# Three convolution taps of the first attention: from diagonal matmuls on TensorE to fused multiply-adds on VectorE

**Trace summary.** One profiled execution on the slowest core, in us unless ns is written; L12 is line 12 of the kernel. 1 busy time (PEld: TensorE's weight loads), 2 busy tenths in 40 slices (PEclk: granted clock), 3 DMA queues, 4 the chain that ended last, 5 costly groups with the idle time before them and its releaser, 6 DMA issues. The chain is left out here.

```text
span 2577.6 us, 23636 instructions
## 1 busy us (share of the span) xinstructions
PE 2040.8 (79%) x7192; PEld 949.6 (37%) x7192; DVE 1960.6 (76%) x2598; ACT 1230.9 (48%) x1813; POOL 952.9 (37%) x522
## 2 busy tenths in 40 slices
PE   6886798867988679885798867988689885898858
PEld 2351243512535124451344413434144441434414
DVE  5769867698676976769767697676976779767796
ACT  4237552375514755147541575415744157431674
POOL 3225613156131651407414074040840418304182
PEclk9998899988999889998899978999889998899988
DMA  3002010020100201002010110101101011010110
GB/s 114 0 1 66 1 34 1 0 66 1 34 1 5 61 1 34 1 21 45 1 34 1 33 33 1 34 0 41 25 0 34 0 41 25 1 34 0 41 25 17
DMA packets 36220, 58.45 MB, mean 23 GB/s; under 512 B 7200, under 2 KB 26912, under 8 KB 36064
## 3 DMA queue, kind: packets, MB, share of 16 engines
q1 hardware_dynamic: 36064, 56.60, 8.7%
HBM read 14.64 MB, written 8.39 MB: 9 GB/s over the span
## 5 line engine op out<-in xcount | busy, mean ns | idle before, releaser
L569 POOL TENSOR_TENSOR arena<-arena 128x1024 f32<-128x1024 f32 x208 | 485.5, 2356 | 307.0 <-DVE arena L1181 285.3
L556 POOL TENSOR_TENSOR arena<-arena 128x1024 f32<-128x1024 f32 x96 | 225.6, 2353 | 625.1 <-DVE arena L978 500.0
L1582 PE MATMUL PS<-arena,phasesum 128*32 128x512 f32 x832 | 357.5, 731 | 22.8 <-ACT arena L775 22.8
L1181 DVE TENSOR_TENSOR_SCAN arena<-PS,arena 128x1024 f32<-128x1024 f32 x144 | 321.2, 2271 | 0.0
L877 DVE TENSOR_TENSOR arena<-arena 128x1024 f32<-128x1024 f32 x168 | 203.0, 1236 | 74.3 <-ACT arena L627 64.5
L596 ACT ACTIVATE h<-xs,neg_mr,rstd 128x256 f32<-128x256 f32 x192 | 99.7, 589 | 319.6 <-DVE neg_mr L859 319.6
L530 POOL TENSOR_TENSOR veps<-mv,eps 128x4 f32<-128x4 f32 x66 | 13.1, 199 | 586.3 <-DVE mv L852 586.3
L1563 PE MATMUL PS<-arena,repof 96*128 96x512 bf16 x128 | 49.1, 473 | 225.5 <-DVE arena L1181 207.7
L1318 PE MATMUL PS<-arena,headsum 128*32 128x512 f32 x672 | 196.4, 632 | 39.1 <-DVE arena L877 29.1
L738 ACT ACTIVATE PS<-arena,theta 128x1024 int32<-128x1024 f32 x128 | 142.8, 1116 | 155.2 <-DVE arena L1121 155.2
L1281 PE MATMUL PS<-hT,wqkv 128*128 128x512 f32 x384 | 180.7, 610 | 3.8 <-ACT arena L627 2.2
(11 more groups left out here) (177 smaller groups left out, 3906.8 us busy)
## 6 DMA issues: line engine op xcount, KB each, us to landing
arena<-arena SPq DMA_DIRECT2D x256, 128.0 KB, 2.4
x_in<-in_x_dram SPq DMA_DIRECT2D x9, 1024.0 KB, 6.4
out_dram<-arena SPq DMA_DIRECT2D x8, 1024.0 KB, 5.3
wqkv<-in_Wqkv_dram SPq DMA_DIRECT2D x1, 768.0 KB, 6.8
kernelof<-const_kernelof_dram SPq DMA_DIRECT2D x1, 512.0 KB, 6.1
xs<-in_W_in_q_dram SPq DMA_DIRECT2D x1, 512.0 KB, 8.4
mask<-const_mask_dram SPq DMA_DIRECT2D x1, 384.0 KB, 5.9
arena<-const_spread_dram SPq DMA_DIRECT2D x1, 384.0 KB, 6.4
```

Of the source, the lines that this page charges most:

```text
L556: pool.tensor_tensor(prods[:, u % NPROD], prods[:, u % NPROD], prods[:, (u - 1) % NPROD], ALU.add)\
L569: pool.tensor_tensor(g[:, part], g[:, part], qpT[:, q], ALU.mult).then_inc(done, 1)
L1181: dve.tensor_tensor_scan(g[:, a], flat, trig_ring[n % 3][:, a], 0.0, ALU.mult, ALU.add)\
L1582: mm = pe.matmul(PS[a:a + 32, 6 + hf], phasesum[:], num_ring[n % NNUM][:, part, HALF * hf:HALF * hf + HALF], start=(mh == 0 and part == 0) ...
```

**Timings so far.**

- median of 3 runs: 2579.95 us (2578.24 to 2583.32)
- profiled execution: 2579.37 us, span 2577.6 us
- TensorE matmul busy: 2040.8 us, 79%
- VectorE busy: 1960.6 us, 76%
- ScalarE busy: 1230.9 us, 48%
- GpSimd busy: 952.9 us, 37%
- TensorE granted clock, mean: 0.914 of full speed

**Reference program.**

```python
offsets = concatenate([0], 2 ** arange(n_pow))        # 0, 1, 2, 4, ..., 512
kg, vg = kh[:, :, posc], vh[:, :, posc]               # posc = max(pos - offset, 0)
w = softmax(where(valid, einsum(q, kg) / sqrt(d), -inf))
tele = einsum('bhsk,bhskd->bhsd', w, vg)
conv = conv_general_dilated(vpad, conv_w, feature_group_count=c)   # KCONV = 7
low = fq @ kv / (z + 1e-6)
h = (tele + conv + low) @ Wo
```

**Patch.**

`tap` moves from the TensorE program to the VectorE program. After the first product of groups 0, 1 and 2 of each half, VectorE waits for that product's own write, then adds the tap's weight times the shifted values to it in place, in one `scalar_tensor_tensor` for each of the two channel tiles. The GpSimd add (or `own_add`) of that group waits for a new semaphore `wv_tap`. The diagonal weights and their preparation go, and the PSUM sum is started by the first `accumulate`.

```diff
-        tap_w = sb("tap_w", [P, NTAP, NC, P])
...
+        wv_tap = sem("wv_tap", 2 * NTAP)
...
                             pool.wait_ge(wv_prod, nth(seq, wv_prod, u + 1))
+                            if a == 0 and g < NTAP:
+                                pool.wait_ge(wv_tap, nth(seq, wv_tap, NTAP * hf + g + 1))
...
                         dve.wait_ge(wv_prod, nth(seq, wv_prod, u + 1))
+                        if g < NTAP:
+                            dve.wait_ge(wv_tap, nth(seq, wv_tap, NTAP * hf + g + 1))
...
+                def tap(hf, n):
+
+                    u = 12 * hf + 3 * n
+                    dst = prods[:, u % NPROD]
+                    b = PAD + HALF * hf - TAPS[n]
+                    j = KCONV - 1 - TAPS[n]
+                    dve.wait_ge(wv_prod, nth(seq, wv_prod, u + 1))
+                    for c in range(NC):
+                        last = dve.scalar_tensor_tensor(dst[:, c], vT[:, c, b:b + HALF], conv_a[:, c, j:j + 1],
+                                                        dst[:, c], ALU.mult, ALU.add)
+                    last.then_inc(wv_tap, 1)
+
                 for o in range(NO + 1):
                     values(0, o)
+                    if o % 3 == 0 and o < 3 * NTAP:
+                        tap(0, o // 3)
                     own_add(0, o)
...
                     values(1, o)
+                    if o % 3 == 0 and o < 3 * NTAP:
+                        tap(1, o // 3)
                     own_add(1, o)
...
-            for c in range(NC):
-                for n, tap in enumerate(TAPS):
-                    j = KCONV - 1 - tap
-                    dve.tensor_scalar(tap_w[:, n, c], ident[:], conv_a[:, c, j:j + 1], None, ALU.mult)\
-                        .then_inc(pro_dve, 1)
...
-                def tap(hf, n):
-
-                    if n == 0 and hf == 0:
-                        pe.wait_ge(kvbd_ready, nth(seq, kvbd_ready, 2))
-                    elif n == 0:
-                        pe.wait_ge(low_ready, nth(seq, low_ready, 4))
-                        pe.wait_ge(w3T_ready, nth(seq, w3T_ready, 4))
-                    for c in range(NC):
-                        b = PAD + HALF * hf - TAPS[n]
-                        pe.matmul(PS[:, sum_bank(hf) + c], tap_w[:, n, c], vT[:, c, b:b + HALF],
-                                  start=(n == 0), stop=False)
...
+                    if (hf, g) == (0, 0):
+                        pe.wait_ge(kvbd_ready, nth(seq, kvbd_ready, 2))
+                    elif g == 0:
+                        pe.wait_ge(low_ready, nth(seq, low_ready, 4))
+                        pe.wait_ge(w3T_ready, nth(seq, w3T_ready, 4))
                     for c in range(NC):
-                        last = pe.matmul(PS[:, sum_bank(hf) + c], ident[:], prods[:, u % NPROD, c], start=False, stop=(g == 3))
+                        last = pe.matmul(PS[:, sum_bank(hf) + c], ident[:], prods[:, u % NPROD, c],
+                                         start=(g == 0), stop=(g == 3))
```

More of the change, by code:

```diff
@@ L407, in build @@
         block = ctx.enter_context(nc.Block())
-        PRO_DVE, PRO_ACT, PRO_POOL = 1 + NTAP * NC, 7, 2 + NC * 6
+        PRO_DVE, PRO_ACT, PRO_POOL = 1, 7, 2 + NC * 6
         @block.sync
@@ L1459, in ripple @@
                 scores((20,))
-                between = {1: [(weights_to_channels, 0, (2,)), (scores_to_tokens, 1)], 2: [(tap, 0, 0)], 3: [(low_z,)], 4: [(tap, 0, 1)],
-                           5: [(low, 0)], 6: [(accumulate, 0, 0), (low, 1)], 7: [(tap, 0, 2), (low, 2)],
+                between = {1: [(weights_to_channels, 0, (2,)), (scores_to_tokens, 1)], 3: [(low_z,)],
+                           5: [(low, 0)], 6: [(accumulate, 0, 0), (low, 1)], 7: [(low, 2)],
                            8: [(accumulate, 0, 1), (low, 3)], 10: [(weights_to_channels, 1, (0, 1))],
@@ L1467, in ripple @@
                         what(*which)
-                between = {0: [(tap, 1, 0)], 1: [(accumulate, 0, 3)], 2: [(tap, 1, 1)], 4: [(tap, 1, 2)],
+                between = {1: [(accumulate, 0, 3)],
                            5: [(accumulate, 1, 0)], 7: [(out_tokens, 0)], 8: [(accumulate, 1, 1)],
```

**Forecast.** VectorE was taken as close to setting the pace in the values stage. Per sequence 9.3 + 6.5 - 8 = 7.8 us, less about 0.5, gave 7.3 us, eight times 58 us: 2638 us, range 2608 to 2656.

**After the run.** Slower: a run takes 2.1% more time than it did.

The changed kernel takes 2634.43 us (median of 4 runs, 2633.43 to 2637.09) against 2579.64 us for the kernel before on the same occasion: 54.8 us or 6.8 us per sequence more, ratio 1.0212 with a 95% interval of 1.0194 to 1.0229.

What follows compares the result with a forecast made beforehand.

Steps and rivals of the forecast that it cites:

- VectorE is close to setting the pace: In the values stage of the first attention, VectorE makes every product, and TensorE and GpSimd work from them.
- The passes' own time: Six added two-instruction VectorE passes in the values stage, some 1.55 us a tap, 9.3 us per sequence.
- A pass with both inputs in SBUF is held until a running GpSimd add ends: On VectorE, five of six new passes meet an add and lose 0.7 to 1.9 us, 6.5 us together.
- The kernel without holds: If no holds come on VectorE's passes, about 3 us a sequence is added, near 2605 us.
- 8 us of idle time taken back: VectorE's waits for spread matmuls and before the last softmax step, behind TensorE's matmul queue, give back 8 us per sequence.
- The removed matmuls as nothing but gain: 24 diagonal matmuls per sequence leave TensorE, 592 ns each, issued about 0.43 us apart, some 10 us removed.
- Nothing was forecast outside the stage: The prediction's sum had no term for stretches outside the values stage of the first attention.
- The 0.5 us of softmax holds that disappear: About 0.5 us per sequence subtracted from the 7.8 us sum for softmax holds that disappear.

**Why the prediction was right in its total, with misses in its terms that cancel.**

The main cause of the slowdown is VectorE's added work. The kernel before with the passes added and the matmuls kept took 2660.2 us, 82 us more than its 2578.1 us. Taking the matmuls away from there gave 26 us back (2634.4 us), so 55 us remain. The forecast was 2638 us, slower by 58, with 2608 to 2656 as the range. The split depends on the order of the two steps: with the matmuls taken away first and no tap on either engine the kernel took 2606.0 us, 28 us more, and the passes then added another 28. The passes cost time either way; the removal of the matmuls costs time without them and gives some back with them.

**VectorE is close to setting the pace: right.** Its busy time in the two halves of the values rose from 46.6 to 59.1 us, and their length by 8.87 us, in the fourth sequence.

**The passes' own time, forecast 9.3 us per sequence: right in kind, a little large.** Six pairs of 1.41 us are 8.5 us. The wait for the product's own write costs about 0.1 us more each: the pass starts 0.78 us after the product's second instruction, where the next product starts 0.66 us after it.

**A pass with both inputs in SBUF is held until a running GpSimd add ends: right, and sized too high.** The forecast laid the passes into the timeline and had five of six held by 0.7 to 1.9 us, 6.5 us per sequence. Five of six were held, by 0.6 to 1.2 us, 4.5 us per sequence. When the passes read one operand from PSUM, none of the 96 instructions took more than 754 ns, with adds running under them, and the kernel took 2611.0 us in place of 2634.4. So the holds, with the higher clock and the later signals that came with their going, are worth about 23 us of the 55. The Trainium skill, SBUF — State Buffer, section "SBUF: two separate sides", states that a VectorE instruction with two SBUF inputs and a GpSimd instruction that reads SBUF exclude each other for a whole instruction; by that rule the PSUM form is free, and the trace agrees: a mean of 747 ns and at most 754, against a mean of 1120 and up to 1902.

**The kernel without holds, forecast near 2605 us: the sum does not give it.** The terms that are left, 9.3 less 8, are 1.3 us per sequence, which is about 2590 us. With the operand in PSUM it was 2611.0 us: in the fourth sequence VectorE worked 7.2 us more in the two halves and they grew by 4.1, so 3.1 us of idle time was taken back there, not 8.

**8 us of idle time taken back: the step that failed most.** Only 3.6 us was: VectorE worked 12.4 us more in the two halves and they grew by 8.9. The forecast held that VectorE's waits for the spread matmuls and for the last softmax steps go when the diagonal matmuls leave TensorE's queue. More than half of that idle time stayed. TensorE, with less to do, was granted 0.77 and 0.88 of its full clock in place of 0.95 and 1.00, so four identity matmuls took up to 3.5 us in place of 1.9, and what was queued behind them came late. VectorE waited 1.44 us for one such spread in the fourth sequence. Before the last two softmax steps it still idled 1.5 and 1.3 us (1.3 and 2.5 before), the first time behind four identity matmuls that took 3.40 us.

**The removed matmuls as nothing but gain: the assumption under those 8 us, and wrong.** Without any of the three taps on either engine the kernel took 2606.0 us, 28 us slower than with the matmuls in place, although it does strictly less. With the matmuls of the second half alone put back it took 2580.9 us, and that half went from 28.6 us at a granted clock of 0.82 back to 25.2 us at 1.00. So the matmuls kept TensorE at its higher level of 2.4 GHz in a stage where TensorE and VectorE wait for each other. Without them, sums of four identity matmuls that followed waits of 1.91 and 0.58 us for GpSimd took 3.21 and 3.78 us, the second at a granted clock of 0.50, the lower level of 1.2 GHz. One wait does not decide it: in the changed kernel a sum that followed 2.18 us of idle time took 1.99 us, at full clock. The Trainium skill, TensorE: Matmul & The Clock Gate, section "What's actually happening", says that a gate sets the array's clock by how busy it has been recently; the traces agree, 0.82 with idle gaps and 1.00 with the matmuls between. How much of the changed kernel's 55 us the lower clock costs is not shown, as no run has the passes at full clock without the matmuls' own time in the queue.

**Nothing was forecast outside the stage: missed, 2 us.** In the fourth sequence the unchanged stretches sum to 2.0 us less. The two feed-forward layers are 1.7 and 1.3 us shorter at clocks 1.00 and 0.92 in place of 0.95 and 0.88, projections and scores 1.2 us shorter at 1.00 in place of 0.97, three others together 2.1 us longer. With passes and matmuls both present they kept their old length, so the removal of the matmuls moved them.

The total came out near because these misses cancel, which is luck: per sequence the holds were 2.0 us too high and the passes 0.8 too high, the idle time taken back 4.4 too high, and 2.0 us of gain elsewhere was not counted; 7.3 us was forecast and 6.8 measured. The 0.5 us of softmax holds that disappear came out.

Moving the passes behind the second product of their group, where GpSimd is mostly idle, cut their time from 13.0 to 9.3 us per sequence and left the kernel at 2634.3 us: the saved holds came back as another held reduction, an unfilled wait for ScalarE and slower matmuls. That a hold is visible in the trace does not say that removing it in this way pays.

**What to carry to other kernels.**

Before work is taken off TensorE, ask whether its matmuls fill gaps in which the engine would idle: here they kept the clock up, and removing them alone made the kernel 28 us slower. Price work moved to VectorE by its own time plus, if both inputs lie in SBUF, what it loses to running GpSimd adds: here a pass took 1.41 us alone and up to 2.57 with an add running, and with an operand in PSUM it lost nothing. Price each side of a move with its own kernel, the removal alone and the addition alone: here they gave +28 and +82 us, and both together gave +55, not their sum.

**What the runs showed of the hardware that was not expected.**

- Twelve more matmuls per sequence made a kernel 25 us faster (2605.97 to 2580.87 us); the granted clock of their stretch was 1.00 instead of 0.82, and a sum of four identity matmuls in it took 1.89 us instead of 3.21.
- The effect of the clock depends on what else is there. With the passes on VectorE the stretch of the second half took 29.5 us both with the matmuls (clock 0.94) and without (0.88).
- The granted clock moved in stretches without an edit: the first feed-forward layer, 6.5 us behind the values, ran at 1.00 in the changed kernel and at 0.95 before, and the second, 173 us behind them, at 0.92 and 0.88, with the same instructions. Why it rose there is left open.
- The same multiply-add, in place, at the same point of the order, takes at most 754 ns with one operand in PSUM and up to 1902 ns with both in SBUF while GpSimd adds.
